# Graph attention on 8 cores: x loaded ahead of the weights, the other q and k weights in two parts, first products reordered, slots laid out anew

## The chip, the cores and the metric

The kernel runs on the 8 cores of one Trainium2 chip. There are 16 samples; each core has two of them (s = 0, 1) and a copy of the weights, and no core talks to another. The metric is the device time in microseconds (us) of the slowest core, from start to end of the program.

## What is computed

Only one layer matters. For each sample, with 512 rows, 512 features and 16 heads of 32:

```python
h = jnp.maximum(_layernorm(x, axis=-1), 0.0)
q = split_heads(h @ Wq.T)
k = split_heads(h @ Wk.T)
v = split_heads(h @ Wv.T)
bias = (adj + adj)[:, None]
a = jnp.einsum('bhnd,bhmd->bhnm', q, k) * scale + bias
p = jax.nn.softmax(a, axis=-1)
o = jnp.einsum('bhnm,bhmd->bhnd', p, v)
out = x + merge_heads(o) @ Wo.T
```

All data are float32. A row whose every score is 0 gives zeros; the kernel handles that in its row factors.

## The kernel before

**Precision.** TensorE multiplies rounded operands (fp32r). So each operand of a projection is split into a rounded "hi" and a remainder "lo", and a product is three parts (hi x hi, lo x hi, hi x lo) of four k-steps each: 12 matmuls of 128x512. Rounding is ScalarE work (`round_...`), the remainder is a subtraction on VectorE or GpSimd (`split_...`).

**Units and slots.** A sample's 16 heads form four chunks of four heads (c = 0 to 3), which is how the columns of the q and k weights are cut: one chunk is 128 columns, 256 KB. A unit g is one head and one block of 128 rows; a chunk has 16 units, both samples 128. The loop over slots treats one unit a step: in slot g TensorE makes the scores of unit g + 2 (`make_scores`, line 625), VectorE adds adj and takes the row maximum (`add_adj_and_max`, line 786), ScalarE takes the exponential (line 949). Units 0 to 7 of a chunk are turned by VectorE in 32x32 blocks (`turn_blocks`, line 798) and 12 transfers from SBUF to SBUF (`exchange`, line 431); units 8 to 15 are transposed by TensorE (line 633) and copied out by ScalarE or VectorE. Then `weigh_v` (line 671) multiplies by v. There are three score banks: scores of unit g wait until unit g - 3 has left VectorE. The ring of probabilities has six places.

**Stacks.** Scores need q and k of a chunk as a stack of 96 rows per head. GpSimd splits `q_raw` and `k_raw` (`split_q`, `split_k`, lines 1102 to 1113), and `fill_stack` (line 444) issues 12 transfers of 128 KB. For chunk 0 of sample 0 q and k come straight from the score banks (`first_qk`, line 542; lines 922, 926, 767, 772).

**Plans.** Everything that is not tied to a unit stands in tables written out by hand. `QK_PLAN[s, c]` has for q and for k: the first slot, how many of the 12 matmuls go into each slot from there, the slot of ScalarE's copy, the slot of GpSimd's split. `V_PLAN`, `O_PLAN`, `NORM_PLAN` and `HT_PLAN` do the same for v, the output product, the second sample's normalisation and its transposes; `BLOCK_LAGS` and `COPIES_BY_VECTOR` place VectorE's turns and copies. Slots -3 to -1 lie ahead of the first unit. The products of q, k, v take turns on two PSUM banks (`bank_freed`): one may start when the product two before it has been copied out.

**The start.** x comes in four tiles of 256 KB, normalised one by one (`row_stats` line 733, `normalise` line 742), transposed by TensorE (line 612), rounded and split. All loads are issued by SyncE (SP) in the order of its program, and it waits in line: what stands behind a wait isn't issued. TensorE fills its waits with products nobody reads (line 680). The weights of chunk 0 are loaded alone (`load_qk`, line 405), rounded (line 891) and split by GpSimd (line 1022); those of chunks 1 to 3 come as one transfer of 768 KB each for q and k, rounded at line 895 and split at lines 756 (q, VectorE) and 1027 (k, GpSimd).

## Time and profile before

| what | value |
|---|---|
| time, median of 2 runs | 217.69 us (217.18 to 218.21) |
| the profiled execution | 217.13 us |
| its span, slowest core (core 2) | 215.4 us |
| spans of all cores | 210.8 to 215.4 us |
| TensorE busy | 200.2 us (93%) |
| VectorE busy | 171.1 us (79%) |
| ScalarE busy | 150.4 us (70%) |
| GpSimd busy | 104.3 us (48%) |

The span runs from the first to the last instruction of a core; the time has 1.7 us more around it. Engines: PE is TensorE's matmul, PEld its weight load, DVE is VectorE, ACT ScalarE, POOL GpSimd, SPq SyncE's queue. A busy share is an average over stages: the waits at the start and at the end lie outside the long middle.

### The profile page before, as it was taken

To read this page: it belongs to the slowest core of one execution; us is meant where nothing else is said; L and a number is where in the kernel's file an instruction comes from. 1 tells how busy PE (TensorE), PEld (TensorE's weight loads), DVE (VectorE), ACT (ScalarE), POOL (GpSimd) and SP (SyncE) were. 2 spreads that over 40 slices of the span, in tenths; PEclk is the share of its full clock that TensorE was granted. 3 is DMA by queue.
4 is the path that set the end of the run, shared out by engine and by line. 5 is a ranking of instruction groups with operands and counts; after the bars stand their busy time and mean duration, and the time that the engine had idled before them with its cause. 6 is when DMAs were issued, how large, how long until landed. Compare 5 with 4: busy or idle time off the path is not lost.

```text
span 215.4 us, 4643 instructions; the slowest of 8 cores (210.8 to 215.4 us)
## 1 busy us (share of the span) xinstructions
PE 200.2 (93%) x1464; PEld 155.6 (72%) x1464; DVE 171.1 (79%) x423; ACT 150.4 (70%) x357; POOL 104.3 (48%) x139
## 2 busy tenths in 40 slices
...
GB/s 111 186 245 266 163 201 207 159 186 207 197 205 67 111 196 190 143 175 169 207 163 207 201 201 203 221 260 206 105 205 201 202 186 177 52 26 208 173 96 188
DMA packets 18504, 38.06 MB, mean 177 GB/s; under 512 B 3760, under 2 KB 4016, under 8 KB 18480
## 3 DMA queue, kind: packets, MB, share of 16 engines
...
## 4 chain that ended last, share of the span: by engine, by line
PE 70%; DVE 10%; ACT 6%; DMA 5%; issue 4%; SPq 4%; DVEq 0%
PE proj_ps L528 18%; PE o_ps L671 12%; PE s_ps L625 11%; PE t_ps L633 9%; PE proj_ps L576 8%; DVE ring L786 4%; DMA rows<-in_x 3%; ACT ring L949 3%; SPq L431 3%; PE proj_ps L600 3%; PE s_ps L542 3%; DVE turned L798 3%; ACT pT L955 2%; DMA swapped<-turned 2%; PE o_ps L680 1%
## 5 line engine op out<-in xcount | busy, mean ns | idle before, releaser
L949 ACT ACTIVATE ring<-ring,neg_max 128x512 f32<-128x512 f32 x128 | 92.1, 721 | 26.4 <-DVE neg_max L786 25.8
L786 DVE CUSTOM_DVE_ANT_0 ring<-s_ps,adj_sb 128x512 f32<-128x512 f32 x128 | 83.8, 675 | 12.4 <-PE s_ps L625 12.2
L625 PE MATMUL s_ps<-qk_stack 96*128 96x512 f32 x128 | 54.1, 445 | 2.8 <-DVE neg_max L786 2.5
L798 DVE STREAM_TRANSPOSE turned<-ring 128x512 f32<-128x512 f32 x64 | 42.5, 693 | 2.3 <-DMA swapped<-turned 2.3
L633 PE MATMUL t_ps<-ident,ring 128*128 128x128 f32 x256 | 38.8, 274 | 1.9 <-ACT pT L955 1.7
L633 PEld LDWEIGHTS t_ps<-ident,ring 128*128 128x128 f32 x256 | 30.9, 140 | 10.6 <-ACT ring L949 2.9
L1089 POOL COPY swapped<-turned 32x1024 f32<-32x1024 f32 x32 | 33.2, 1037 | 3.5 <-POOL qk_parts L1104 0.8
L625 PEld LDWEIGHTS s_ps<-qk_stack 96*128 96x128 f32 x128 | 23.5, 189 | 11.1 <-DVE neg_max L786 6.3
L955 ACT ACTIVATE pT<-t_ps 128x512 f32<-128x512 f32 x38 | 22.4, 589 | 4.5 <-PE t_ps L633 4.3
L949 ACT ACTIVATION_READ_ACCUMULATOR ring<-ring,neg_max 128x1 f32 x128 | 24.5, 191 | 0.0
L803 DVE COPY pT<-t_ps 128x512 f32<-128x512 f32 x26 | 17.9, 690 | 7.7 <-PE t_ps L633 7.3
L1064 POOL TENSOR_TENSOR wq_lo<-oT,wq_hi 128x512 fp32r<-128x512 f32 x3 | 3.8, 1279 | 19.3 <-ACT wq_hi L974 19.3
L1056 POOL TENSOR_TENSOR r_row<-r_small 128x512 f32<-128x512 f32 (+2 forms) x10 | 8.8, 877 | 8.9 <-DVE r_small L814 6.1
L1018 POOL TENSOR_TENSOR rstd<-var_eps,norm_power 128x1 f32<-128x1 f32 x8 | 5.3, 662 | 13.1 <-DVE var_eps L737 13.0
L1111 POOL CAST qk_parts<-k_raw 128x512 fp32r<-128x512 f32 x7 | 4.3, 612 | 14.2 <-DMA qk_stack<-qk_parts 13.8
L733 DVE BATCH_NORM_STATS2 stats<-rows 128x6 f32<-128x512 f32 x8 | 5.5, 690 | 7.0 <-DMA rows<-in_x 7.0
L680 PE MATMUL o_ps<-ident 128*128 128x128 f32 x52 | 9.4, 357 | 1.5 <-POOL ident L1117 1.5
L786 DVE DVE_READ_ACCUMULATOR2_ANT neg_max<- 128x1 f32 x128 | 10.7, 83 | 0.0
L1064 POOL TENSOR_TENSOR oT_lo<-oT,oT_hi 128x512 fp32r<-128x512 f32 x4 | 5.2, 1294 | 11.0 <-ACT oT_hi L974 11.0
L576 PE MATMUL proj_ps<-wv_lo,hT_hi 128*128 128x512 f32 x32 | 9.9, 396 | 0.4 <-DVE wv_lo L762 0.4
L680 PEld LDWEIGHTS o_ps<-ident 128*128 128x128 f32 x52 | 9.0, 270 | 1.5 <-POOL ident L1117 1.5
L821 DVE TENSOR_TENSOR oT<-o_ps,oT 128x512 f32<-128x512 f32 (+2 forms) x10 | 5.6, 561 | 5.4 <-PE o_ps L671 5.4
...
## 6 DMA issues: line engine op xcount, KB each, us to landing
...
rows<-in_x SPq DMA_DIRECT2D x8, 256.0 KB, 5.4
adj_sb<-in_adj SPq DMA_DIRECT2D x8, 256.0 KB, 4.4
v_first<-in_x SPq DMA_DIRECT2D x8, 256.0 KB, 3.4
out<-v_first SPq DMA_DIRECT2D x7, 256.0 KB, 2.4
...
wo_stage<-in_wo SPq DMA_DIRECT2D x4, 256.0 KB, 6.3
```

The lines of the kernel that those rows point to most:

```text
L528: mm = nc.tensor.matmul(out_ps, lhs[part == 1](k), rhs[part == 2](k), start=(i == 0), stop=(i == STEPS - 1))
L576: mm = nc.tensor.matmul(proj_bank("v", s, nt), operands[0][part == 1](k), operands[1][part == 2](k), start=(i == 0), stop=(i == STEPS - 1))
L625: nc.tensor.matmul(s_ps[:, g % (AHEAD + 1), :], stack[:, 0, j, nt * P:(nt + 1) * P], stack[:, 1, j, :], start=True, stop=True).then_inc(sc ...
L633: mm = nc.tensor.transpose(t_bank("p", g)[:, m * P:(m + 1) * P], ring[:, g % RING, m * P:(m + 1) * P], ident[:, :])
L671: mm = nc.tensor.matmul(o_ps[j * HD:(j + 1) * HD, first * P:end * P], v_sb[s][:, m, h * HD:(h + 1) * HD], moving, start=(m == 0), stop=(m ...
L680: nc.tensor.matmul(o_ps[:, 0:P], ident[:, :], ident[:, :], start=True, stop=True)
L786: nc.vector.tensor_tensor_reduce(ring[:, g % RING, :], s_ps[:, g % (AHEAD + 1), :], adj_sb[:, nt, :], -2.0, 3e38, ALU.add, ALU.min, neg_ma ...
L798: nc.vector.transpose(turned_by_unit[:, u], ring[:, g % RING, :]).then_inc(blocks_T, 1)
L803: nc.vector.tensor_copy(pT_of(g), t_bank("p", g)).then_inc(pT_copied, 1)
L949: nc.scalar.activation(ring[:, g % RING, :], ring[:, g % RING, :], ACT.Exp, bias=neg_max[:, g % UNITS:g % UNITS + 1], scale=-1.0, accum_ou ...
L955: nc.scalar.activation(pT_of(g), t_bank("p", g), ACT.Copy).then_inc(pT_copied_act, 1)
L1089: nc.gpsimd.tensor_copy(by_quad[1][quad, r], by_quad[0][quad, r]).then_inc(kept, 1)
```

## The change

- SP loads the four tiles of x first, then the chunk 0 weights of q and k. It waits for x tile 0 instead of tile 2 before it issues Wv.
- The weights of chunks 1 to 3 come in two parts: chunk 1 (256 KB) ahead of the first `fill_stack`, chunks 2 and 3 (512 KB) behind it, each for q and k. ScalarE rounds the second parts in slots 2 and 3, GpSimd splits both of them there (before, VectorE split q's), and TensorE waits for the second part at chunk 2.
- The first sample's adj tiles 1 to 3 and the second sample's x tiles are loaded in another order, behind the second parts.
- The twelve groups of four products that make the first q and k are in another order; those that use the lo weights of k stand last. GpSimd splits the chunk 0 weights only when all four tiles are normalised. VectorE normalises tile 3 ahead of its first split of h.
- All tables of slots have new numbers: q of chunk 1 in slots -2 to 0, k of chunk 1 as 12 products in slot 2, k and q of chunk 2 from slots 3 and 6; statistics of the second sample from slot 5; in the last chunk five copies out of eight by VectorE (units 9, 12, 13, 14, 15) where there were two (units 11, 14), in chunk 5 three where there were four, in chunks 0, 1 and 2 one, four and five where there were two, three and six. In SP's later order some loads, exchanges and stores change places.

```diff
-BLOCK_LAGS = (4, 3, 3, 3, 2, 2, 1, 1)
-
-COPIES_BY_VECTOR = ((2, 3), (1, 2, 6), (0, 1, 2, 4, 6, 7), (0, 1, 2, 4), (1, 2, 4), (1, 2, 4, 5), (0, 2))
-LAST_COPIES_BY_VECTOR = (2, 3, 4, 11, 14)
...
-QK_PLAN = {(0, 1): ((-2, (11, 0, 1), 1, 1), (0, (2, 2, 8), 3, 8)),
...
+BLOCK_LAGS = (4, 3, 2, 2, 2, 2, 1, 1)
+
+COPIES_BY_VECTOR = ((2,), (1, 2, 4, 6), (1, 2, 4, 6, 7), (0, 1, 2, 4), (1, 2, 4), (2, 4, 5), (0, 2))
+LAST_COPIES_BY_VECTOR = (1, 2, 3, 5, 7, 9, 12, 13, 14, 15)
...
+QK_PLAN = {(0, 1): ((-2, (6, 4, 2), 1, 1), (2, (12,), 3, 3)),
+           (0, 2): ((6, (4, 7, 1), 9, 9), (3, (4, 6, 0, 2), 7, 17)),
...
-          (0, 2): (-3, (6, 6), 0),
-          (0, 3): (2, (1, 3, 6, 1, 1), 7),
...
+          (0, 2): (-3, (1, 11), 0),
+          (0, 3): (0, (2, 0, 10), 3),
...
+W_PARTS = ((1, 2), (2, 4))
+W_REST_AT = {'q': 2, 'k': 3}
...
+LAST_PART = {"q": 1, "k": 1}
...
-            def load_qk(k, w, first, last, done):
-                sp.dma_start(staged(k, first, last), w[:, first:last]).then_inc(done, 16)
+            def load_qk(k, w, part):
+                chunks = W_PARTS[part]
+                sp.dma_start(staged(k, *chunks), w[:, slice(*chunks)]).then_inc(w_in[k][part], 16)
+
+            def load_first_qk(k, w):
+                sp.dma_start(staged(k, 0, 1), w[:, 0:1]).then_inc(w_first_in[k], 16)
...
-            load_x(0, 0)
-            load_x(0, 1)
-            load_qk("q", wq, 0, 1, w_first_in["q"])
-            load_x(0, 2)
-            load_x(0, 3)
-            load_qk("k", wk, 0, 1, w_first_in["k"])
-
-            sp.wait_ge(x_in[2], 16)
+            for nt in range(NT):
+                load_x(0, nt)
+            load_first_qk("q", wq)
+            load_first_qk("k", wk)
+
+            sp.wait_ge(x_in[0], 16)
             load_v(0)
             load_v(1)
-            load_qk("q", wq, 1, CHUNKS, w_in["q"])
+            load_qk("q", wq, 0)
             load_adj(0, 0)
+            load_qk("k", wk, 0)
+            fill_stack(0, 0)
+            load_qk("q", wq, 1)
+            load_qk("k", wk, 1)
+            load_adj(0, 1)
             sp.wait_ge(hT_made, NT)
             load_x(1, 1)
-            load_qk("k", wk, 1, CHUNKS, w_in["k"])
-            fill_stack(0, 0)
-            load_adj(0, 1)
-            load_x(1, 2)
-            load_adj(0, 3)
             load_x(1, 0)
             load_adj(0, 2)
             load_wo(0)
             load_x(1, 3)
+            load_adj(0, 3)
+            load_x(1, 2)
...
-                done = (w_first_hi, w_first_lo) if chunk == 0 else (w_hi_done, w_lo_done)
-                pe.wait_ge(done[part][which], 1)
+                if chunk == 0:
+                    pe.wait_ge((w_first_hi, w_first_lo)[part][which], 1)
+                else:
+                    pe.wait_ge((w_hi_done, w_lo_done)[part][which], min(chunk, 2))
...
             first_qk("q", 0, 0)
             transpose_h(0, 2)
             first_qk("k", 0, 0)
-            transpose_h(0, NT - 1)
+            transpose_h(0, 3)
             first_qk("q", 0, 2)
+            first_qk("k", 0, 2)
+            first_qk("q", 1, 0)
+            first_qk("k", 1, 0)
             first_qk("q", 0, 1)
-            first_qk("q", 1, 0)
-            first_qk("k", 0, 2)
-            first_qk("k", 1, 0)
+            first_qk("q", 1, 2)
             first_qk("q", 1, 1)
-            first_qk("q", 1, 2)
+            first_qk("k", 1, 2)
             first_qk("k", 0, 1)
             first_qk("k", 1, 1)
-            first_qk("k", 1, 2)
...
-            split_hT(0, 0)
             normalise(0, 3)
-            split_hT(0, 1)
-            split_hT(0, 2)
-            split_hT(0, 3)
+            for nt in range(NT):
+                split_hT(0, nt)
             split_first_q()
             split_first_k()
             split_wv(0)
             split_wv(1)
-            split_w("q")
+            split_w("q", 0)
...
+                for k, at in W_REST_AT.items():
+                    if slot == at:
+                        round_w(k, 1)
...
+            pool.wait_ge(h_done, NT)
             split_first_w("q")
             split_first_w("k")
-            split_w("k")
+            split_w("k", 0)
             for slot in range(SLOTS + CU + PER):
+                for k, at in W_REST_AT.items():
+                    if slot == at:
+                        split_w(k, 1)
```

SP (SyncE), from its first transfer; `rows` holds x, `turned` Wv, `swapped` the weights of q and k, `qk_stack<-qk_parts` is a stack. Before:

```order
L396 DMA rows<-in_x 128x512 x2
L405 DMA swapped<-in_wq 128x512
L396 DMA rows<-in_x 128x512 x2
L405 DMA swapped<-in_wk 128x512
L409 DMA turned<-in_wv 128x1024 x2
L405 DMA swapped<-in_wq 128x1536
L402 DMA adj_sb<-in_adj 128x512
L396 DMA rows<-in_x 128x512
L405 DMA swapped<-in_wk 128x1536
L444 DMA qk_stack<-qk_parts 32x2x512 x12
L402 DMA adj_sb<-in_adj 128x512
L396 DMA rows<-in_x 128x512
```

After:

```order
L401 DMA rows<-in_x 128x512 x4
L414 DMA swapped<-in_wq 128x512
L414 DMA swapped<-in_wk 128x512
L418 DMA turned<-in_wv 128x1024 x2
L411 DMA swapped<-in_wq 128x512
L407 DMA adj_sb<-in_adj 128x512
L411 DMA swapped<-in_wk 128x512
L453 DMA qk_stack<-qk_parts 32x2x512 x12
L411 DMA swapped<-in_wq 128x1024
L411 DMA swapped<-in_wk 128x1024
L407 DMA adj_sb<-in_adj 128x512
L401 DMA rows<-in_x 128x512 x2
```

The two tiles of x that stood behind Wq's chunk 0 are ahead of it; 512 KB of the weights moved from ahead of the stack to behind it for each of q and k, ahead of adj tile 1.

PE (TensorE), from the first scores of unit 0 in slot -2; `s_ps<-qk_stack` are scores, `proj_ps<-wv` v, `proj_ps<-hT,wq` and `,wk` q and k. Before:

```order
L625 MATMUL s_ps<-qk_stack 128x512
L576 MATMUL proj_ps<-wv_hi,hT_lo 128x512 x2
L576 MATMUL proj_ps<-wv_lo,hT_hi 128x512 x4
L528 MATMUL proj_ps<-hT_hi,wq_hi 128x512 x4
L528 MATMUL proj_ps<-hT_hi,wq_lo 128x512 x4
L528 MATMUL proj_ps<-hT_lo,wq_hi 128x512 x3
L625 MATMUL s_ps<-qk_stack 128x512 x2
L528 MATMUL proj_ps<-hT_lo,wq_hi 128x512
L528 MATMUL proj_ps<-hT_hi,wk_hi 128x512 x2
L625 MATMUL s_ps<-qk_stack 128x512
L528 MATMUL proj_ps<-hT_hi,wk_hi 128x512 x2
L625 MATMUL s_ps<-qk_stack 128x512
```

After:

```order
L636 MATMUL s_ps<-qk_stack 128x512
L587 MATMUL proj_ps<-wv_hi,hT_hi 128x512 x3
L587 MATMUL proj_ps<-wv_hi,hT_lo 128x512 x4
L587 MATMUL proj_ps<-wv_lo,hT_hi 128x512 x4
L537 MATMUL proj_ps<-hT_hi,wq_hi 128x512 x4
L537 MATMUL proj_ps<-hT_hi,wq_lo 128x512 x2
L636 MATMUL s_ps<-qk_stack 128x512
L537 MATMUL proj_ps<-hT_hi,wq_lo 128x512 x2
L537 MATMUL proj_ps<-hT_lo,wq_hi 128x512 x2
L636 MATMUL s_ps<-qk_stack 128x512
L537 MATMUL proj_ps<-hT_lo,wq_hi 128x512 x2
L587 MATMUL proj_ps<-wv_hi,hT_hi 128x512 x2
```

Unit 0's scores come five products of v earlier; units 1 and 2 are no longer together. Still after, the next rows of TensorE:

```order
L636 MATMUL s_ps<-qk_stack 128x512 x2
L587 MATMUL proj_ps<-wv_hi,hT_hi 128x512 x2
L587 MATMUL proj_ps<-wv_hi,hT_lo 128x512 x4
L587 MATMUL proj_ps<-wv_lo,hT_hi 128x512 x4
L537 MATMUL proj_ps<-hT_hi,wk_hi 128x512 x4
L537 MATMUL proj_ps<-hT_hi,wk_lo 128x512 x4
L537 MATMUL proj_ps<-hT_lo,wk_hi 128x512 x4
L636 MATMUL s_ps<-qk_stack 128x512
L537 MATMUL proj_ps<-hT_hi,wk_hi 128x512 x4
L636 MATMUL s_ps<-qk_stack 128x512
```

Between the scores of units 4 and 5 now lie ten products of v and the twelve of k, chunk 1; k of chunk 2 follows at once.

POOL (GpSimd), from the split of the chunk 0 weights. Before:

```order
L1022 TENSOR_TENSOR wq_lo<-swapped,wq_hi 128x512
L1022 TENSOR_TENSOR wk_lo<-swapped,wk_hi 128x512
L1027 TENSOR_TENSOR wk_lo<-swapped,wk_hi 128x1536
L1102 CAST qk_parts<-q_raw 128x512
L1104 TENSOR_TENSOR qk_parts<-q_raw,qk_parts 128x512
L1111 CAST qk_parts<-k_raw 128x512
L1113 TENSOR_TENSOR qk_parts<-k_raw,qk_parts 128x512
```

After:

```order
L1037 TENSOR_TENSOR wq_lo<-swapped,wq_hi 128x512
L1037 TENSOR_TENSOR wk_lo<-swapped,wk_hi 128x512
L1043 TENSOR_TENSOR wk_lo<-swapped,wk_hi 128x512
L1118 CAST qk_parts<-q_raw 128x512
L1120 TENSOR_TENSOR qk_parts<-q_raw,qk_parts 128x512
L1043 TENSOR_TENSOR wq_lo<-swapped,wq_hi 128x1024
L1043 TENSOR_TENSOR wk_lo<-swapped,wk_hi 128x1024
L1127 CAST qk_parts<-k_raw 128x512
L1129 TENSOR_TENSOR qk_parts<-k_raw,qk_parts 128x512
```

The 1536-column split is now 512 columns; two of 1024 columns came in between the split of q and that of k for chunk 1.

## Rows read from the trace of the kernel before

**Rows 1.** Spans and mean TensorE clock of three cores.
```profile
core 2: 215.4 us, clock 0.992
...
core 4: 214.5 us, clock 1.000
...
core 7: 213.8 us, clock 0.990
```

**Rows 2.** Core 2, busy time by engine in stretches; last: granted clock, DMA share, GB/s.
```profile
11.10:15.00 3.90, 3.84 (x20) 3.85 (x21) 3.83 (x8) 1.12 (x2) 3.22 (x4) 0.56 0.95 265
...
31.80:138.00 106.20, 106.09 (x737) 82.80 (x737) 94.91 (x241) 84.44 (x206) 59.95 (x73) 1.00 0.74 180
40.00:66.00 26.00, 25.89 (x185) 20.28 (x183) 25.50 (x66) 20.43 (x50) 13.65 (x18) 1.00 0.78 180
138.00:215.40 77.40, 68.02 (x576) 49.57 (x574) 60.91 (x157) 53.35 (x134) 34.51 (x53) 1.00 0.66 164
```

**Rows 3.** Core 2, timeline of the start: start us, us, engine, line, what.
```profile
1.64 0.43 SPq L405 DMA_DIRECT2D swapped<-in_wq  x1
...
9.55 0.69 DVE L733 BATCH_NORM_STATS2 stats<-rows 128x6 f32<-128x512 f32 x1 [3.50 <-DMA rows<-in_x]
...
14.61 0.87 PE L542 MATMUL s_ps<-hT_hi,wq_hi 128*128 128x256 f32 x4
```

**Rows 4.** Core 4, timeline, the same steps.
```profile
9.46 0.69 DVE L733 BATCH_NORM_STATS2 stats<-rows 128x6 f32<-128x512 f32 x1 [3.46 <-DMA rows<-in_x]
...
13.05 0.37 PE L542 MATMUL s_ps<-hT_hi,wq_hi 128*128 128x256 f32 x1
```

**Rows 5.** Core 7, timeline, unread products ahead of the second transpose, first q product.
```profile
6.83 1.73 PE L680 MATMUL o_ps<-ident 128*128 128x128 f32 x14
...
11.07 0.71 PE L542 MATMUL s_ps<-hT_hi,wq_hi 128*128 128x256 f32 x4
```

**Rows 6.** Core 2, transfers issued from 1.6 to 1.8 us; last: us to landing.
```profile
swapped<-in_wq SPq DMA_DIRECT2D x1, 256.0 KB, 7.0
```

**Rows 7.** Core 4, transfers issued from 1.6 to 1.8 us.
```profile
swapped<-in_wq SPq DMA_DIRECT2D x1, 256.0 KB, 7.2
```

**Rows 8.** Core 2, timeline, VectorE's normalising with and without GpSimd beside it.
```profile
12.03 0.54 DVE L742 TENSOR_SCALAR rows<-rows,mean_var,rstd 128x512 f32<-128x512 f32 x1
...
12.94 1.27 POOL L1022 TENSOR_TENSOR wq_lo<-swapped,wq_hi 128x512 fp32r<-128x512 f32 x1
13.08 1.41 DVE L742 TENSOR_SCALAR rows<-rows,mean_var,rstd 128x512 f32<-128x512 f32 x1
```

**Rows 9.** Waits of TensorE from 29 to 138 us, core 2: us, times, longest.
```profile
PE proj_ps L528 <- ACT v_first L944: 0.9, 1, 0.9
```

**Rows 10.** Core 2, timeline from the end of the first q and k on.
```profile
21.51 0.63 PE L576 MATMUL proj_ps<-wv_hi,hT_hi 128*128 128x512 f32 x2
...
23.13 7.80 SPq L444 DMA_DIRECT2D qk_stack<-qk_parts  x12
...
29.12 0.40 PE L625 MATMUL s_ps<-qk_stack 96*128 96x512 f32 x1
...
32.80 1.08 PE L528 MATMUL proj_ps<-hT_hi,wq_lo 128*128 128x512 f32 x4
...
33.72 0.85 PE L528 MATMUL proj_ps<-hT_lo,wq_hi 128*128 128x512 f32 x3
...
38.99 0.69 DVE L786 CUSTOM_DVE_ANT_0 ring<-s_ps,adj_sb 128x512 f32<-128x512 f32 x1 [0.27 <-PE s_ps L625]
...
41.26 8.22 SPq L444 DMA_DIRECT2D qk_stack<-qk_parts  x12
```

**Rows 11.** Core 2, timeline of GpSimd: the split of q of chunk 1.
```profile
36.94 0.61 POOL L1102 CAST qk_parts<-q_raw 128x512 fp32r<-128x512 f32 x1 [5.27 <-ACT q_raw L933]
37.63 1.30 POOL L1104 TENSOR_TENSOR qk_parts<-q_raw,qk_parts 128x512 fp32r<-128x512 f32 x1
```

**Rows 12.** Core 2, transfers issued from 33.9 to 34.2 us, the seventh behind the stack.
```profile
rows<-in_x SPq DMA_DIRECT2D x1, 256.0 KB, 6.7
```

More of the change, by code:

```diff
@@ L73 @@
+O_PLAN = {(0, 0): (80, (5, 0, 4, 0, 0, 0, 0, 2, 1), 89),
[3 rows of a table added]
+LAST_O_PLAN = {0: (111, 118, 125, 132),
+               1: (119, 120, 120, 132),
+               2: (125, 126, 127, 139),
+               3: (125, 133, 140, 141),
+               4: (126, 128, 141, 146)}
+NORM_PLAN = ((5, 13), (6, 17), (9, 18), (13, 18))
+HT_PLAN = ((16, 16, 18), (18, 18, 21), (18, 21, 22), (22, 22, 23))
 WEIGH_BLOCKS_AT, WEIGH_AT, WEIGH_LAST_AT = 14, 6, 6
 WEIGH_LAST_BLOCKS_AT = 9
-FINISH_AT = {'invert': 3, 'spread': 6, 'copy': 6, 'normalise': 8, 'round': 8}
@@ L77 @@
-FINISH_LAST_AT = {'invert': 4, 'spread': 6, 'copy': 7, 'normalise': 7, 'round': 8, 'split': 9}
-FINISH_LAST_BLOCKS_AT = {'invert': 1, 'spread': 6, 'copy': 7, 'normalise': 10, 'round': 10, 'split': 12}
-ROUND_WO_AT = (63, 67, 76, 85)
+FINISH_AT = {'invert': 3, 'spread': 6, 'copy': 7, 'normalise': 8, 'round': 8}
+FINISH_LAST_AT = {'invert': 3, 'spread': 6, 'copy': 7, 'normalise': 7, 'round': 7, 'split': 10}
+FINISH_LAST_BLOCKS_AT = {'invert': 1, 'spread': 6, 'copy': 7, 'normalise': 10, 'round': 10, 'split': 11}
@@ L174, in graph_attention @@
         w_first_in = {k: sem(f"w{k}_first_in") for k in "qk"}
-        w_in = {k: sem(f"w{k}_in") for k in "qk"}
+        w_in = {k: [sem(f"w{k}_in{part}") for part in range(2)] for k in "qk"}
         wv_in = [sem(f"wv_in{half}") for half in range(2)]
@@ L485, in _ @@
             fill_stack(0, 2)
+            load_wo(1)
             exchange(1)
-            load_wo(1)
             fill_stack(0, 3)
```

66 lines of the change are left out of this document (33 added, 33 removed), and 21 rows, old and new, of tables (O_PLAN, QK_PLAN, V_PLAN).

## The prediction

> **What bounds the kernel now.** I read the cores first, then a table of busy time by stretch, then the timeline of the start. Cores 2, 4 and 7 end at 215.4, 214.5 and 213.8 us [rows 1]; the slowest sets the time. From 31.8 to 138 us TensorE is busy 106.09 of 106.2 us at the full clock [rows 2], and from 29 to 138 its only wait is one of 0.9 us [rows 9]. So through the middle the kernel is TensorE's work, whose amount the change leaves alone: what can move is when it begins, the stalls ahead of 32 us, and stalls that the new slots bring in. From 40 to 66 us VectorE is nearly as full, 25.50 of 26 us [rows 2]: a delay of VectorE there has 0.5 us of cover. After 138 us TensorE is busy 68.02 of 77.4 us [rows 2]; there the engines wait for each other.
>
> The start hangs on x tile 2. In core 2 its statistics begin at 9.55 us, and the first real q product at 14.61, 5.06 later [rows 3]. In core 4 it is 9.46 and 13.05, 3.59 later [rows 4]. The 1.5 us more in core 2 is the clock: after its idle time the granted clock of 11.1 to 15 us is 0.56 of full [rows 2], the 1.2 GHz level for most of it. Core 7 starts its q at 11.07 [rows 5].
>
> **The change, part by part.** I call E the time at which the first q and k are finished, 21.51 us in core 2 [rows 10].
>
> *x ahead of the weights.* Tile 2 stood fourth in SP's row and is third now. In core 2 the third transfer (Wq, issued at 1.64) landed 7.0 later, at 8.6 [rows 3, 6]; in core 4 7.2 later, at 8.8 [rows 4, 7]. If a place in the row keeps its time, tile 2 lands at 8.6 instead of 9.55 (0.9 gained) and at 8.8 instead of 9.46 (0.6 gained). Core 2 idles 0.9 us less, which I take to spare it the low clock: another 1.5. It drops to 215.4 - 2.4 = 213.0, and core 4 sets the time with 214.5 - 0.6 = 213.9. The slowest core gains 1.5. The bounds: nothing, if the low clock hits a core anyway and tile 2 is no earlier; 2.4, in the first rival. Wq's chunk now lands two places later than it did, but its product stands 3.6 us behind tile 2 and needs one rounding, which I take as no longer than a split's 1.27 [rows 8]: covered.
>
> *GpSimd waits for the normalising.* Beside GpSimd's split of Wq a normalise took 1.41 us; without it 0.54 [rows 8]. The split now comes behind all four. TensorE has other products to do in that time, so of the 0.87 I count 0.2 as gained; bounds 0 and 0.87. The lo weights are ready two splits later (2 x 1.27 [rows 8]), and the reordered groups put five others ahead of the first that needs one. Price nothing, and under 0.5 if that cover is too short.
>
> *From E to unit 5.* A 128x512 product takes 0.23 us: four from 32.80 to 33.72 [rows 10]. Before, 30 products of v came ahead of unit 0's scores, which stood at E + 7.6 [rows 10]; now 25, so E + 6.45. The stack allows that: its first three transfers are issued by E + 3.6, and land in 2 to 3 us. Unit 0's exponential and the copy of v behind it come 1.15 us earlier against TensorE's products, and the 0.9 us wait for that copy [rows 9] goes. What is late next there is nothing; TensorE gains 0.9.
>
> Then TensorE has 11 + 6 products to unit 1, 4 to unit 2, 4 to unit 3, none to unit 4, and 22 to unit 5: 47 products and 5 scores at 0.23 put unit 5's scores at E + 18.4. Chunk 2's k is next, and needs the lo part of Wk, which is GpSimd's. GpSimd first splits q of chunk 1. That q is done at E + 12.5, copied by 13.3, split in 2.0 (0.69 to the second instruction, which takes 1.30 [rows 11]), so at 15.3. Then two splits of 1024 columns, each twice the 1.27 of 512 [rows 8]: E + 20.3. TensorE is at k at E + 18.7. It waits 1.6 us. Against the 0.9 gained: 0.7 lost on TensorE's path. The loads must be there too. The seventh tile of 256 KB behind the first stack landed at 33.99 + 6.7 = 40.7 [rows 12], 9.8 us after the stack's issue ended at 30.93 [rows 10]: 1.4 us a tile. Now come two tiles of Wq, two of Wk, one of adj behind the stack's end at E + 9.4: Wk at E + 15.0, adj tile 1 at E + 16.4. ScalarE rounds Wk at about E + 16.5, ahead of GpSimd's turn at 17.8: hidden by 1 us.
>
> VectorE's way: unit 4 waits for adj tile 1 until 16.4, where its scores are there at E + 13. Its own 0.69 [rows 10] and three turns behind it, taken as long each, end at E + 19.2, just when unit 5 arrives. Before, unit 5 began at 38.99, E + 17.5 [rows 10]. So VectorE enters its full stretch 1.5 us later, with one turn more done, 0.9 net; cover 0.5. That makes 0.4. The larger of the two paths counts, not their sum: +0.7. Bounds: -0.9, if GpSimd is as early as TensorE, and +3 if loads are 3 us later (the rival of the late second parts).
>
> The k of chunk 1 is split behind the two parts, by E + 22.3, so the second stack is issued then instead of at E + 19.75 [rows 10]. The scores of its units come some 10 us later: covered; the exchange behind it has about 1 us left by my count.
>
> *Slots from there on.* TensorE waits for nothing until 138 us, so moves there neither gain nor save its time, and can only add. In the last stretch VectorE makes one copy fewer in chunk 5 and three more in the last chunk, where ScalarE is relieved. I count the one copy as -0.4 and the rest as nothing. Bounds -3 (a third of the 9.4 us in which TensorE idles after 138 [rows 2]) and +1.5.
>
> *Sum.* -1.5 - 0.2 + 0.7 - 0.4 = -1.4 us on the profiled execution's 217.13 (span 215.4 and 1.7 around it): 215.7. That execution lies 0.56 under the median of 217.69. I forecast 216.0, half of that offset added.
>
> **The rivals.**
>
> *The start was blocked by the weights themselves.* VectorE waits 3.50 us for tile 2 with only 256 KB of Wq ahead of it [rows 3], and behind Wq the next tile took 0.9. If reading Wq causes the stop, x tiles 2 and 3 land by 6 us, and TensorE's own row is the limit: in core 7 the unread products run from 6.83 for 1.73 [rows 5], then a transpose of 0.5 and as many again of 1.5, so q at 10.5 in every core. Core 7, at 11.07 now, gains 0.6 and ends at 213.2, the others below. The start is worth 2.2 instead of 1.5: 215.3; if the later loads are as quick, TensorE's wait stays GpSimd's. For it: the gap itself. Against it: the gap may belong to the time, when all eight cores read at once. The Trainium skill, HBM Reference, section Specifications, gives each core of a pair about 358 GB/s when both stream; by that tile 2 would be there before 6 us, and the sum would be this rival's.
>
> *The second parts come late; slower than before.* Two weight parts of 512 KB stand ahead of adj tile 1. Place: unit 4 on VectorE and k of chunk 2 on TensorE. At the start VectorE waited 3.50 us for one tile [rows 3]. If such a stop of 3 us falls here, adj lands at E + 19.4 and Wk's lo part, rounded at 19, is done at 21.6; VectorE meets unit 5 at E + 22.0, 3.9 us late less the cover: 3.4 in place of my 0.7. The time is 218.7. It decides, against the gain of 2.1 elsewhere, from adj tile 1 landing 1.8 us later than I have it, E + 18.2. The Trainium skill speaks for it: DMA: Bandwidth & Descriptors, section Latency and other measured facts, says that an access to HBM takes 0.2 us on average and 2 us under high load, and the earlier issue of Wv adds load. No row here separates that.
>
> *The end gets shorter.* Five copies by VectorE in the last chunk, other exchanges and output products take a third of TensorE's 9.4 idle us: 213.0. Against it: the last exchange hangs on VectorE's turns, which the change leaves where they were.
>
> **How the numbers follow.** Forecast 0.5, blocked start 0.17, late second parts 0.2, shorter end 0.13. The range 213.0 to 219.0 takes in the three rivals' values and leaves out their outer ends. Two per cent, about what a measurement of this kernel can tell from no change, is 4.4 us: under 213.3 is faster, over 222.0 slower. Faster holds most of the last rival's chance, 0.11; slower only the far end of late parts, 0.03; within, 0.86.
>
> **What would show it.** In the profile after: x tile 2's statistics in core 2 near 8.6 us (near 6: the first rival), no stretch of low clock ahead of 15 us, no wait of L528 for a copy of v, unit 0's scores 6.45 us behind the first product of v, a wait of 1 to 2 us of TensorE between unit 5's and unit 6's scores that ends with GpSimd's split of Wk, VectorE's wait for adj ahead of unit 4. I am wrong if TensorE's busy middle has other waits of over 1 us, if adj tile 1 comes after E + 18, or if the stretch behind 138 us changes by over 1.5 us.

## The result, and the profile after

The changed kernel takes 219.0 us (median, 217.35 to 222.53), the kernel before on the same chips 217.31. The ratio is 1.008, with a 95% interval of 1.0047 to 1.0113: slower by 0.8%, where I had forecast faster by 0.8%. (Ratios are taken without disturbed runs, so one can differ from the ratio of two medians.)

The profiled execution took 217.94 us. Its cores:

```profile
core 0: 210.9 us, clock 1.000
core 1: 214.9 us, clock 0.984
core 2: 211.7 us, clock 1.000
core 3: 214.5 us, clock 0.992
core 4: 211.6 us, clock 1.000
core 5: 215.2 us, clock 0.992
core 6: 209.9 us, clock 1.000
core 7: 216.2 us, clock 0.992
```

Before, three of the slower cores had 213.8 to 215.4 us [rows 1]. Now four have 209.9 to 211.7, and four 214.5 to 216.2, one of each kind in every pair (0 and 1, 2 and 3, ...). In other executions the even core can be the slow one, and now and then both or none. Cores 7 and 6 are compared from here on.

The start, core 7, timeline (answers to [rows 3 to 5]):

```profile
6.37 0.69 DVE L744 BATCH_NORM_STATS2 stats<-rows 128x6 f32<-128x512 f32 x1
...
11.26 0.63 ACT L902 ACTIVATE wq_hi<-swapped 128x512 fp32r<-128x512 f32 x1 [3.49 <-DMA swapped<-in_wq]
...
12.52 0.72 PE L553 MATMUL s_ps<-hT_hi,wq_hi 128*128 128x256 f32 x4 [1.83 <-ACT hT_hi L929]
```

x tile 2 is read at 6.37 us (6.30 to 7.14 over the cores; 7.33 to 9.55 before). But ScalarE now waits for Wq's chunk 0, until 11.26. In core 6 the same rounding and the first q product come 2.9 and 2.1 us sooner:

```profile
8.32 0.63 ACT L902 ACTIVATE wq_hi<-swapped 128x512 fp32r<-128x512 f32 x1 [0.82 <-DMA swapped<-in_wq]
...
10.40 0.71 PE L553 MATMUL s_ps<-hT_hi,wq_hi 128*128 128x256 f32 x4
```

E is 19.27 us in core 7 and 17.15 in core 6. It was 21.51 in the slowest core before [rows 10]. Next, the transfers behind the first stack and what waits for them, core 7, timeline from 28 us:

```profile
28.59 0.58 SPq L411 DMA_DIRECT2D swapped<-in_wq  x1
...
35.97 1.06 ACT L907 ACTIVATE wq_hi<-swapped 128x1024 fp32r<-128x1024 f32 x1 [2.71 <-DMA swapped<-in_wq]
37.11 2.38 POOL L1043 TENSOR_TENSOR wq_lo<-swapped,wq_hi 128x1024 fp32r<-128x1024 f32 x1 [2.51 <-ACT wq_hi L907]
...
37.64 1.04 ACT L907 ACTIVATE wk_hi<-swapped 128x1024 fp32r<-128x1024 f32 x1
...
37.92 0.69 DVE L799 CUSTOM_DVE_ANT_0 ring<-s_ps,adj_sb 128x512 f32<-128x512 f32 x1 [4.58 <-DMA adj_sb<-in_adj]
...
39.44 2.36 POOL L1043 TENSOR_TENSOR wk_lo<-swapped,wk_hi 128x1024 fp32r<-128x1024 f32 x1
...
41.95 1.67 PE L537 MATMUL proj_ps<-hT_hi,wk_hi 128*128 128x512 f32 x4 [3.85 <-POOL wk_lo L1043]
...
43.84 1.91 PE L537 MATMUL proj_ps<-hT_hi,wk_lo 128*128 128x512 f32 x4
...
47.06 1.08 PE L537 MATMUL proj_ps<-hT_hi,wq_hi 128*128 128x512 f32 x4
```

Read it upwards: TensorE waits 3.85 us for GpSimd's split of Wk, which stands behind its split of Wq. GpSimd could begin the two only when ScalarE had rounded Wq, and ScalarE waited 2.71 us for Wq, whose transfer took 7.4 us. VectorE waits 4.58 us for adj tile 1. Look also at the last three rows. Four products take 1.91 us at 43.84 and 1.08 at 47.06: the clock had fallen. Core 7 by stretches (core 2's were [rows 2]; the fields are those, the third from the end is the granted clock):

```profile
11.10:15.00 3.90, 2.48 (x21) 2.51 (x22) 1.35 (x2) 2.62 (x5) 2.52 (x2) 1.00 0.95 272
...
38.00:41.90 3.90, 0.10 (x1) 0.00 (x0) 3.83 (x10) 3.17 (x7) 3.90 (x3) 1.00 0.88 331
41.90:46.00 4.10, 4.05 (x11) 3.22 (x12) 2.49 (x8) 0.82 (x2) 2.26 (x4) 0.58 0.24 56
46.00:50.00 4.00, 4.00 (x19) 3.29 (x18) 3.84 (x9) 2.08 (x5) 0.66 (x2) 1.00 0.88 207
31.80:138.00 106.20, 102.07 (x709) 79.43 (x708) 91.33 (x233) 83.16 (x202) 64.20 (x75) 0.98 0.74 185
138.00:216.20 78.20, 70.64 (x591) 50.75 (x590) 63.78 (x163) 54.67 (x138) 34.46 (x53) 1.00 0.68 170
```

In the 4.1 us after the wait the granted clock is 0.58 of full, the 1.2 GHz level for most of it: 0.42 x 4.1 = 1.7 us of products lost on top of the wait. (Core 1 is worse: 0.50 over the 5.1 us behind its wait, some 2.6 us lost.) The middle, busy 106.09 us before, is busy 102.07. Behind 138 us TensorE idles 7.6 us, 9.4 before.

Core 6, timeline, the two waits at the same place:

```profile
33.19 0.69 DVE L799 CUSTOM_DVE_ANT_0 ring<-s_ps,adj_sb 128x512 f32<-128x512 f32 x1 [1.98 <-DMA adj_sb<-in_adj]
...
37.31 1.17 PE L537 MATMUL proj_ps<-hT_hi,wk_hi 128*128 128x512 f32 x4 [1.34 <-POOL wk_lo L1043]
```

And core 6 by stretches:

```profile
38.00:42.00 4.00, 4.00 (x19) 3.25 (x18) 3.41 (x10) 1.27 (x5) 2.15 (x3) 1.00 0.33 79
```

After 1.34 us of wait the clock stays at full. The transfers of the two second parts and of Wq's chunk 0, core 7 (answers to [rows 6, 7, 12]; size, then us to landing):

```profile
swapped<-in_wq SPq DMA_DIRECT2D x1, 512.0 KB, 7.4
swapped<-in_wk SPq DMA_DIRECT2D x1, 512.0 KB, 8.0
...
swapped<-in_wq SPq DMA_DIRECT2D x1, 256.0 KB, 8.7
```

In core 6 chunk 0 took 5.7 us, and the second Wk part 5.3:

```profile
swapped<-in_wk SPq DMA_DIRECT2D x1, 512.0 KB, 5.3
...
swapped<-in_wq SPq DMA_DIRECT2D x1, 256.0 KB, 5.7
```

Where the time went, slowest core against slowest core, by the start of VectorE's turn at a unit:

| stretch | before, core 2 | after, core 7 | difference |
|---|---|---|---|
| start of the span to E | 21.5 | 19.3 | -2.2 |
| E to unit 48 (chunk 3) | 75.7 | 79.9 | +4.2 |
| unit 48 to the end | 118.2 | 117.0 | -1.2 |
| span | 215.4 | 216.2 | +0.8 |

E to unit 48 was 75.7 to 75.8 us in all eight cores before. After, it is 76.2 to 76.6 in the fast core of each pair, and 79.6 to 80.6 in the slow one.

### The profile page after: what moved, and what is told of

It is laid out like the page before. It is cut to its first block, busy times and chain, and to the rows that moved or that the text cites. A ratio compares the mean times of both kernels' runs of the same rounds, so it can differ in the third digit from the quotient of the medians.

```text
span 216.2 us, 4651 instructions; the slowest of 8 cores (209.9 to 216.2 us)
## 1 busy us (share of the span) xinstructions
PE 200.3 (93%) x1464; PEld 154.7 (72%) x1464; DVE 169.6 (78%) x424; ACT 149.9 (69%) x358; POOL 106.1 (49%) x141
## 4 chain that ended last, share of the span: by engine, by line
PE 65%; SPq 11%; DMA 10%; DVE 6%; issue 3%; POOL 2%; ACT 1%; DVEq 0%; POOLq 0%
PE proj_ps L537 16%; PE o_ps L682 12%; PE s_ps L636 11%; PE t_ps L644 10%; DMA swapped<-in_wq 7%; SPq L440 6%; PE proj_ps L587 5%; PE proj_ps L611 4%; SPq L453 3%; DMA swapped<-turned 3%; PE s_ps L553 3%; DVE turned L811 2%; DVE ring L799 2%; PE t_ps L654 1%; PE s_ps L611 1%
## 5 line engine op out<-in xcount | busy, mean ns | idle before, releaser
L799 DVE CUSTOM_DVE_ANT_0 ring<-s_ps,adj_sb 128x512 f32<-128x512 f32 x128 | 83.6, 675 | 16.9 <-PE s_ps L636 12.2
L636 PE MATMUL s_ps<-qk_stack 96*128 96x512 f32 x128 | 53.5, 446 | 1.2 <-DVE neg_max L799 1.0
L816 DVE COPY pT<-t_ps 128x512 f32<-128x512 f32 x27 | 18.6, 689 | 9.9 <-PE t_ps L644 9.6
L967 ACT ACTIVATE pT<-t_ps 128x512 f32<-128x512 f32 x37 | 21.6, 583 | 0.3
L1072 POOL TENSOR_TENSOR r_row<-r_small 128x512 f32<-128x512 f32 (+2 forms) x10 | 8.7, 873 | 11.1 <-DVE r_small L827 5.8
L537 PE MATMUL proj_ps<-hT_hi,wk_hi 128*128 128x512 f32 x28 | 9.2, 417 | 3.8 <-POOL wk_lo L1043 3.8
L986 ACT ACTIVATE wq_hi<-oT 128x512 fp32r<-128x512 f32 (+2 forms) x6 | 2.9, 490 | 10.1 <-DVE oT L834 10.1
L587 PE MATMUL proj_ps<-wv_hi,hT_hi 128*128 128x512 f32 x32 | 9.7, 399 | 0.0
L587 PE MATMUL proj_ps<-wv_lo,hT_hi 128*128 128x512 f32 x32 | 9.2, 395 | 0.4 <-DVE wv_lo L775 0.4
L691 PE MATMUL o_ps<-ident 128*128 128x128 f32 x52 | 8.0, 319 | 1.5 <-POOL ident L1133 1.5
L1120 POOL TENSOR_TENSOR qk_parts<-q_raw,qk_parts 128x512 fp32r<-128x512 f32 x7 | 9.1, 1299 | 0.6
L1129 POOL TENSOR_TENSOR qk_parts<-k_raw,qk_parts 128x512 fp32r<-128x512 f32 x7 | 9.1, 1293 | 0.6
```

The source lines that it names most:

```text
L537: mm = nc.tensor.matmul(out_ps, lhs[part == 1](k), rhs[part == 2](k), start=(i == 0), stop=(i == STEPS - 1))
L587: mm = nc.tensor.matmul(proj_bank("v", s, nt), operands[0][part == 1](k), operands[1][part == 2](k), start=(i == 0), stop=(i == STEPS - 1))
L636: nc.tensor.matmul(s_ps[:, g % (AHEAD + 1), :], stack[:, 0, j, nt * P:(nt + 1) * P], stack[:, 1, j, :], start=True, stop=True).then_inc(sc ...
L799: nc.vector.tensor_tensor_reduce(ring[:, g % RING, :], s_ps[:, g % (AHEAD + 1), :], adj_sb[:, nt, :], -2.0, 3e38, ALU.add, ALU.min, neg_ma ...
L816: nc.vector.tensor_copy(pT_of(g), t_bank("p", g)).then_inc(pT_copied, 1)
L967: nc.scalar.activation(pT_of(g), t_bank("p", g), ACT.Copy).then_inc(pT_copied_act, 1)
```

## The experiments

Line numbers are the changed kernel's. Each ratio is to the kernel before, with its 95% interval. "Behind the stack" means after the first `fill_stack` in SP's row.

**The start alone, and its reverse.** The kernel before with the new order of the first loads:

```diff
-            load_x(0, 0)
-            load_x(0, 1)
+            for nt in range(NT):
+                load_x(0, nt)
             load_qk("q", wq, 0, 1, w_first_in["q"])
-            load_x(0, 2)
-            load_x(0, 3)
             load_qk("k", wk, 0, 1, w_first_in["k"])
 
-            sp.wait_ge(x_in[2], 16)
+            sp.wait_ge(x_in[0], 16)
```

> Kernel before with only the start order of loads of the change (four tiles of x, Wq, Wk, wait for x tile 0). Theory: tables and parts as before, so no new wait in the middle; the late cores' first products of v come at 19.3 instead of 19.5 to 21.5, time 216.3, ratio 0.995. Rival (chunk 0's weights late): ratio 0.999 to 1.003.

215.57 us, 0.9922 (0.9876 to 0.9968). In the profiled execution, at 218.77 us one of the two longest, x tile 2 is read at 6.1 to 7.6 us in all cores and E is 16.9 to 19.0; what made it long lies behind E. The wait for the copy of v stays at 0.86 us. The start gains, by itself, 1.7 us (0.8%). The changed kernel with the start of before (the same change reversed):

> Changed kernel with the start order of loads of before (x0, x1, Wq chunk 0, x2, x3, Wk chunk 0, wait for x tile 2, then Wv). Theory (x first gains at the start, about 1.5 us in the slowest core, and the loss lies later): x tile 2 comes at 7.3 to 9.5 us instead of 6.3 to 7.1, the first products of v in the late cores 1 to 2 us later, time 220.3, ratio 1.014. Rival (the weights of chunk 0, now last, cost the late cores as much as x gains them): under 0.5 us of difference, ratio 1.006 to 1.010.

220.76 us, 1.0175 (1.0102 to 1.0249). In core 5, VectorE, timeline:

```profile
10.12 0.69 DVE L746 BATCH_NORM_STATS2 stats<-rows 128x6 f32<-128x512 f32 x1 [4.11 <-DMA rows<-in_x]
```

The stop of [rows 3] is back, and E is up to 22.07. So the start is worth about 0.8% to 1% in either kernel, and the rest of the change costs more than that: 1.6%, from 0.9922 to 1.008.

**What stops x tile 2.** The changed kernel, run once, with adj tile 0 third in the row, where the kernel before had Wq (adj tile 0's load behind Wv goes):

```diff
-            for nt in range(NT):
-                load_x(0, nt)
+            load_x(0, 0)
+            load_x(0, 1)
+            load_adj(0, 0)
+            load_x(0, 2)
+            load_x(0, 3)
...
-            load_adj(0, 0)
```

> The changed kernel with adj tile 0 third in SP's first row: x tiles 0 and 1, adj tile 0, x tiles 2 and 3, then Wq and Wk. One look at when VectorE starts the statistics of x tile 2. If before's stop of 3.5 us for x tile 2 came from reading the weights (all 16 samples' cores read the same 256 KB at once), a tile that each core reads for itself does not cause it, and x tile 2 comes at most one place (0.7 us) later than in the changed kernel: 6.5 to 7.8 us in all cores. If it came from the place in the row or from the time of the transfer, x tile 2 comes at 8 to 9.5 us in several cores, as before. Whole time: up to 1 us above the changed kernel with the first, 1.5 to 2.5 with the second.

x tile 2 is read at 7.38 to 8.23 us, between my two answers. One tile more ahead of it costs 1.3 us in the mean of the cores (7.88 against 6.58 in the changed kernel), not the 0.7 I wrote. Core 0:

```profile
8.05 0.69 DVE L746 BATCH_NORM_STATS2 stats<-rows 128x6 f32<-128x512 f32 x1 [1.68 <-DMA rows<-in_x]
```

VectorE waits 1.68 us here and 2.27 in the worst core, not 3.5, and no core is past 8.3, where half of them were past 8.9 before. That leans to the weights as the cause; one execution, of 219.8 us, does not settle it.

**Second parts ahead of the stack.** The changed kernel with

```diff
             load_qk("k", wk, 0)
-            fill_stack(0, 0)
             load_qk("q", wq, 1)
             load_qk("k", wk, 1)
+            fill_stack(0, 0)
```

> Changed kernel, but both second parts are issued ahead of the first stack instead of behind it. Theory (in the late cores the loads behind the stack come late, the rest of the wait is GpSimd's q split standing ahead of k's): the wait of the late cores falls to the 1.3 to 1.9 us of the others, and VectorE's wait for adj tile 1 of 4.3 to 4.7 us shortens by over 2; unit 0's scores stay 6.5 us behind the first product of v; time 216.9, ratio 0.998. Rival (the 1 MB gets in the way of the stack, which is why it was put behind): the stack lands later, unit 0's scores move by 1 to 3 us, ratio 1.01 or more.

214.56 us, 0.9876 (0.9811 to 0.9941). Core 7:

```profile
39.09 1.17 PE L537 MATMUL proj_ps<-hT_hi,wk_hi 128*128 128x512 f32 x4 [1.34 <-POOL wk_lo L1043]
```

The wait is 1.34 us in all eight cores, no engine waits for a second part or for adj, and E to unit 48 is 75.8 to 76.2. Unit 0's scores stay at E + 6.47. The gain on the changed kernel is 4.4 us, twice the 2.1 that I expected, as I had left out the clock: in core 7 the wait is 2.5 us shorter and the 1.7 us of low clock are gone. Two loads moved take 2% off: the late landing is the loss.

**k before q.** The changed kernel with the second parts behind the stack, Wk first in loading, rounding and splitting:

```diff
-W_REST_AT = {'q': 2, 'k': 3}
+W_REST_AT = {'k': 2, 'q': 3}
...
-            load_qk("q", wq, 1)
             load_qk("k", wk, 1)
+            load_qk("q", wq, 1)
```

> Changed kernel, but the second part of Wk (chunks 2 and 3) is loaded, rounded and split ahead of that of Wq. Theory (the loss is TensorE's wait for the lo part of Wk ahead of k of chunk 2): GpSimd has that part 2.4 us earlier, so the wait falls from 3.5 to 3.8 us to about 1.4 in the cores whose loads come late and from 1.3 to 1.9 to nothing in the others; time about 2.4 us under the changed kernel, 216.6, ratio to before 0.997. Rival (the other numbers in the tables of slots cost it): the wait shrinks, but it was cover for something else, and the time moves by under 0.5 us, ratio 1.006 to 1.009.

215.84 us, 0.994 (0.9892 to 0.9988). TensorE's wait ends with ScalarE's copy of v now: 0.95 us in four cores, 1.1 to 2.96 in the others, where that copy stands in ScalarE's row behind its waits for the second parts. The longest, core 2:

```profile
40.59 1.19 PE L537 MATMUL proj_ps<-hT_hi,wk_hi 128*128 128x512 f32 x4 [2.96 <-ACT v_first L956]
```

The four products behind it take 1.19 us: the clock was still full. Cores 4 and 6, on the other hand, wait almost the same time, 1.94 and 1.96 us, and only core 6 pays for it with the clock (third from the end: 1.00 and 0.64):

```profile
38.20:42.20 4.00, 4.00 (x17) 3.31 (x18) 3.93 (x11) 1.92 (x5) 3.92 (x3) 1.00 0.44 168
```

```profile
38.20:42.20 4.00, 3.97 (x11) 3.13 (x12) 3.93 (x11) 1.86 (x5) 3.92 (x3) 0.64 0.74 221
```

This run also shows what late loads cost on VectorE's side. Core 1:

```profile
36.92 0.69 DVE L799 CUSTOM_DVE_ANT_0 ring<-s_ps,adj_sb 128x512 f32<-128x512 f32 x1 [4.20 <-DMA adj_sb<-in_adj]
...
38.43 1.19 PE L537 MATMUL proj_ps<-hT_hi,wk_hi 128*128 128x512 f32 x4 [0.95 <-ACT v_first L956]
```

VectorE has adj at E + 18.3 there (17.9 in core 5), TensorE waits 0.95 us, and unit 48 comes at E + 76.9 and 76.7. In cores 0 and 3, with the same wait of TensorE and adj at E + 16.5 to 16.7, it comes at 75.5 and 75.6. Not all of this need be adj's: ScalarE waits for the second Wk part too, 1.94 and 2.03 us in cores 1 and 5, under 0.6 in cores 0 and 3.

**adj tile 1 first.** The changed kernel with

```diff
+            load_adj(0, 1)
             load_qk("q", wq, 1)
             load_qk("k", wk, 1)
-            load_adj(0, 1)
```

> The changed kernel with adj tile 1 ahead of the two second weight parts, all still behind the first stack. Theory (the late weights cost, by TensorE's wait for GpSimd's split; VectorE's wait for adj is covered by it): VectorE's wait for adj tile 1 falls from 2 to 4.6 us to under 1, the weights land 1 to 1.5 us later, TensorE's wait for GpSimd grows from 3.5 to 3.85 to about 4.5 to 5.3 us in the late core of each pair, and the kernel is 0.5 to 1.5 us slower than the changed one: 219.5 to 220.5, ratio 1.011 to 1.017. Rival (VectorE's wait for adj tile 1 is what costs, since it enters its full stretch late): 1 to 3 us faster than the changed kernel, ratio 0.995 to 1.003.

219.35 us, 1.0107 (1.0064 to 1.015). Core 1:

```profile
33.14 0.69 DVE L799 CUSTOM_DVE_ANT_0 ring<-s_ps,adj_sb 128x512 f32<-128x512 f32 x1
...
43.05 1.19 PE L537 MATMUL proj_ps<-hT_hi,wk_hi 128*128 128x512 f32 x2 [5.30 <-POOL wk_lo L1043]
```

VectorE's wait is under 0.5 us, TensorE's is 3.0 to 5.3 us, and nothing is gained. In the changed kernel VectorE's wait for adj, on which I had put the break-even, was covered by TensorE's longer one; k_first, where TensorE's is short, puts what it hides at 1.4 us at most.

**Both edits, and the next wait.** Second parts ahead of the stack and k before q:

```diff
-W_REST_AT = {'q': 2, 'k': 3}
+W_REST_AT = {'k': 2, 'q': 3}
...
-            fill_stack(0, 0)
-            load_qk("q", wq, 1)
             load_qk("k", wk, 1)
+            load_qk("q", wq, 1)
+            fill_stack(0, 0)
```

> The changed kernel with the second weight parts issued ahead of the first stack (parts_ahead) and, in SP's row, ScalarE's rounding and GpSimd's splits, k before q. In parts_ahead all eight cores kept a TensorE wait of 1.34 us for GpSimd's split of Wk, which stood behind Wq's split of 2.4 us. Theory (two separate causes: the loads' lateness and GpSimd's order): Wk is ready 2.4 us sooner, so this wait ends; what is late next is the PSUM bank of k of chunk 2, freed by ScalarE's copy of v, as in k_first, about 0.95 us. So 0.4 us less than parts_ahead's 214.6: 214.2, ratio about 0.985. Rival (the two edits remove the same wait, and GpSimd's q split, now later, holds k of chunk 1 or q of chunk 2): a TensorE wait of over 1.3 us stays somewhere before 66 us, 214.6 to 215.5, ratio 0.988 or more.

214.14 us, 0.9868 (0.9832 to 0.9904). The wait is 0.95 us in every core and ends with the copy of v. With that copy one slot earlier as well:

```diff
-          (0, 3): (0, (2, 0, 10), 3),
+          (0, 3): (0, (2, 0, 10), 2),
```

> As `both`, and ScalarE copies v of chunk 3 out one slot earlier (slot 2 instead of 3), so that the bank of k of chunk 2 is free sooner. Theory: TensorE then has no wait from unit 0's scores to 138 us; it gains the 0.95 us of `both` and nothing else: 213.3, ratio about 0.981. Rival: the copy, earlier in ScalarE's row, delays the exponential of the unit behind it by about 0.6 us, or its own wait for the product of v holds ScalarE's row: a wait of similar size stays and the time is that of `both` within 0.3 us.

214.12 us, 0.9888 (0.9846 to 0.9929). The wait is gone in all cores, and the time is the same: the rival had the time right, but not its reason, since no wait of that size stayed. The units tell why. In core 7 the scores of unit 6 come 1.2 us sooner (E + 19.6, 20.8 in `both`), but VectorE takes them only 0.2 us sooner (21.1, 21.3). Unit 8 comes to VectorE at E + 25.1 (25.4 in `both`), unit 16 at 33.9 (34.1 to 34.2), unit 20 at 39.4 to 40.0 (39.3 to 39.8), unit 48 at 75.6 to 76.4 (75.5 to 75.9). TensorE's earlier products meet a full VectorE. Core 7 of `both_v`, one stretch (VectorE is the third busy time):

```profile
40.00:66.00 26.00, 25.21 (x179) 18.32 (x178) 25.39 (x66) 20.88 (x51) 13.86 (x19) 1.00 0.75 174
```

**Wv later.** The kernel of `both`, SP waiting for Wq's chunk 0 ahead of Wv:

```diff
-            sp.wait_ge(x_in[0], 16)
+            sp.wait_ge(w_first_in["q"], 16)
```

> The kernel of `both`, where SP waits for Wq's chunk 0 instead of x tile 0 before it issues Wv and all that is behind it. In `both` the first q product started at 10.2 to 12.4 us, latest in cores where ScalarE waited 2.5 to 3.3 us for Wq's chunk 0, issued at 2.58. Theory (Wq is late in one core of a pair because Wv's 1 MB, issued from 3.5 us on, shares the queues and the memory with it): Wq lands 1 to 2 us sooner in those cores, the first q product starts at 10.2 to 10.9 us in all cores, and E is 17.0 to 17.6 everywhere; 1 to 1.5 us off the slowest cores: 213.0, ratio about 0.981. Rival (the first six loads of the two cores compete among themselves, and Wv has no part in it): Wq is as late as in `both`, the time no better, 214.1 to 215, since Wv comes 5 us later and may be late for v at E.

219.47 us, ratio 1.0004 (0.9946 to 1.0063). The profiled execution, 221.78 us, was the longest of twelve. In it ScalarE waits over 2.5 us for Wq's chunk 0 in one core instead of three, but core 2 is as late as ever (3.11 us). The first stack, behind Wv in SP's row, is late: TensorE waits for it 2.7, 3.6 and 6.1 us in three cores. Core 4:

```profile
29.94 0.79 PE L636 MATMUL s_ps<-qk_stack 96*128 96x512 f32 x1 [6.11 <-DMA qk_stack<-qk_parts]
```

So neither time came (213.0 and 214.1 to 215 were expected): I had left out what stands behind Wv. Why one core of a pair gets Wq late stays open.

**GpSimd's wait for the normalising.** The kernel of `both` with

```diff
-            pool.wait_ge(h_done, NT)
```

> The kernel of `both` without GpSimd's wait for the normalising of all four tiles. One look. Theory (my term of 0.2 us for this wait): a normalise beside GpSimd's split takes 1.41 instead of 0.54 us in the cores where Wq lands early, and E comes 0.2 to 0.87 us later there, counted from x tile 2's statistics; in cores where Wq lands late the split comes behind the normalising anyway, and nothing changes. Rival: Wq lands behind the normalising in all cores now, and the wait is worth nothing anywhere: E less the first q product stays 6.75.

In core 4, whose Wq was early, VectorE and GpSimd meet again:

```profile
9.92 1.27 POOL L1037 TENSOR_TENSOR wq_lo<-swapped,wq_hi 128x512 fp32r<-128x512 f32 x1
9.99 1.50 DVE L753 TENSOR_SCALAR rows<-rows,mean_var,rstd 128x512 f32<-128x512 f32 x1 [0.44 <-POOL rstd L1033]
```

There E is 7.56 us behind the first q product, with the wait 6.75; in two more cores 7.08 and 7.13. In the five others it stays 6.75, four of them with a late Wq and among these the two slowest: the whole took 213.66 us, once. The wait is worth 0.3 to 0.8 us, in cores that don't set the time.

**The copies by VectorE.** The kernel of `both` with `BLOCK_LAGS`, `COPIES_BY_VECTOR` and `LAST_COPIES_BY_VECTOR` of the kernel before:

```diff
-BLOCK_LAGS = (4, 3, 2, 2, 2, 2, 1, 1)
+BLOCK_LAGS = (4, 3, 3, 3, 2, 2, 1, 1)
...
-LAST_COPIES_BY_VECTOR = (1, 2, 3, 5, 7, 9, 12, 13, 14, 15)
+LAST_COPIES_BY_VECTOR = (2, 3, 4, 11, 14)
```

> The kernel of `both` with the block lags and the copies by VectorE of the kernel before (two copies instead of five in the last chunk, four instead of three in chunk 5, two, three and six instead of one, four and five in chunks 0 to 2). One look, read by VectorE's turn at a unit, counted from E. In `both` unit 96 comes to VectorE at E + 137.0 to 140.0, unit 127 36.9 us behind it and the end 18.2 behind that; before 38.4 and 17.1. Theory (the new copies move 1.2 us from the units to the tail, and are worth about 0.3 us in sum): unit 96 to unit 127 about 38, unit 127 to the end about 17.3. Rival (the new slots of the output products and exchanges make both differences): both stay as in `both`, 36.9 and 18.2. Ahead of unit 48, VectorE's two and six copies in chunks 0 and 2 make the full stretch longer by 0.3 to 1 us.

215.05 us, once. Unit 96 to unit 127 takes 36.2 us (mean of the cores; 36.9 in `both`), the end comes 18.8 behind (18.2): the opposite sign of my theory, and no net effect. Nor from unit 48 to the end, where chunk 5 (units 80 to 95) lies too: 117.3 against 117.4 us. What the new copies do bring lies earlier: unit 48 is at E + 76.3 to 77.2 with the old ones, 75.5 to 75.9 with the new.

## Why the prediction was wrong, step by step

**What bounds the kernel.** Right in the main: E and the stalls ahead of 42 us made the difference. But I took the middle for TensorE's work alone, with VectorE nearly full. `both_v` takes a wait of 0.95 us off TensorE and gains nothing: there it is VectorE's work.

**x ahead of the weights: right in sign, wrong in its working.** x tile 2 came at 6.3 to 7.1 us, not 8.6 to 8.8: the row did not keep its time by places, and the first rival was right on the tile. But I called Wq's landing "covered". It landed 8.1 to 8.7 us after its issue in the slow core of each pair, and became the thing that q waits for (first q product at 12.52 in core 7; the rival had 10.5). The two misses together left 1.7 us for the start, near the 1.5 of the sum by luck. The clock of 11.1 to 15 us, 0.56 in [rows 2], was 1.00, as I took it to be.

The Trainium skill's HBM Reference, section Specifications, which that rival drew on, gives each core of a pair about 358 GB/s when both stream. The trace disagrees. Core 6 and then core 7 after, by stretches (the last two fields are the DMA share and GB/s):

```profile
7.00:9.00 2.00, 2.00 (x18) 1.81 (x18) 1.90 (x5) 1.13 (x2) 0.78 (x1) 1.00 1.11 341
...
28.00:36.00 8.00, 7.97 (x35) 6.21 (x33) 4.61 (x11) 5.06 (x10) 5.44 (x4) 1.00 0.88 300
```

```profile
7.00:9.00 2.00, 2.00 (x21) 2.00 (x20) 1.86 (x8) 0.60 (x1) 0.78 (x1) 1.00 0.96 86
...
28.00:36.00 8.00, 8.00 (x36) 6.43 (x36) 2.10 (x6) 3.09 (x8) 1.90 (x2) 1.00 0.81 177
```

Core 7's queues are nearly as busy as core 6's, 96% and 81%, and move a quarter and 0.6 of its bytes. The measurement decides: core 7 had far less than that share, and if the two cores start together, which the traces do not show, the pair moved 427 and 477 GB/s.

**GpSimd waits for the normalising: right in size by luck.** In the cores that set the time E stood 6.75 us behind the first q product, 6.90 to 6.99 before: 0.2. But the wait did not do it. In no_hwait the late cores keep their 6.75 without it, and so do those of x_first_alone, which never had it: where Wq lands late, GpSimd splits it behind the normalising anyway. The wait is worth 0.3 to 0.8 us in the other cores.

**From E to unit 5.** Unit 0's scores at E + 6.45: measured 6.47. Unit 5's at E + 18.4: measured 18.4. The wait for the copy of v went, as said. TensorE's wait for GpSimd's split of Wk was forecast at 1.6 us and is 1.34 where nothing is late. In the fast core of each pair the whole step is right: 0.5 to 0.9 us lost, +0.7 forecast; adj tile 1 read at E + 16.0 to 16.6, 16.4 forecast.

**The step that failed is the landing of the second parts.** I took 1.4 us a tile, from one transfer in one core [rows 12], for all cores. In the slow core Wk landed at E + 18.0 instead of 15.0 (core 7; 15.4 to 16.0 in the fast cores), so TensorE's wait was 3.85 us and not 1.6, and the term of +0.7 measured +4.2; adj tile 1 was read at E + 18.65, past the break-even of 18.2 that the second rival named. That rival, at 0.2, is what happened: it gave 218.7 us, and 219.0 was measured. Its wait was sized well (Wk's lo part done at E + 22.5; it had 21.6). But it, too, put the break-even on VectorE's side, where adj_first shows that nothing is to be gained while TensorE waits longer, and it missed a term: behind the wait of 3.85 us TensorE's clock was low. So 218.7 is close to 219.0 partly by luck. Core 7 loses against core 6 up to unit 48: 2.5 us more wait and 1.7 of clock, 4.2 together, 3.7 measured (core 6 has 0.6 us of small waits behind it, core 7 0.3).

**Later slots.** -0.4 was forecast, -1.2 measured in the slowest core, within the bounds. The reason given, one copy fewer in chunk 5, is not borne out: old_copies shows no net effect of the copies behind unit 48. In the two slowest cores most of the -1.2 lies between units 48 and 96 (63.0 us before, 61.9 after), where the cores of one execution differ by 2.3 us among themselves, so it may be no effect at all. Over all cores unit 127 comes sooner behind unit 96 (36.9 us after, 38.4 before, means), and the end later behind unit 127 (18.3 against 17.4). Here the clock has a part that I had not looked at. Core 0 before:

```profile
185.00:189.00 4.00, 2.59 (x10) 1.50 (x8) 4.00 (x10) 2.56 (x6) 1.52 (x3) 1.00 0.01 2
189.00:193.00 4.00, 3.88 (x13) 3.04 (x13) 2.77 (x10) 3.79 (x11) 3.31 (x6) 0.57 0.87 199
```

TensorE has 2.59 us of work in four, and then a clock of 0.57. The clock falls so in four cores before (0, 1, 6 and 7, from 189 to 192 us on); the slowest, core 2, is not among them. They take 39.2 to 39.5 us from unit 96 to 127, the four others 37.0 to 37.9. Core 0 after:

```profile
189.00:193.00 4.00, 4.00 (x21) 2.94 (x21) 3.54 (x13) 3.75 (x11) 3.36 (x6) 1.00 0.87 197
```

No core after has it, which by that difference is 0.9 of the 1.5 us that the mean falls. Which slot does that, and what does the rest, was not tried.

**The sum.** Forecast: -1.5 - 0.2 + 0.7 - 0.4. Measured in the slowest core: -2.2 + 4.2 - 1.2 = +0.8. All terms but one are within 1 us. The one that isn't rests on a landing time, and I gave its lateness a chance of 0.2, although [rows 3] already showed a tile that kept VectorE waiting 3.50 us, and [rows 3 to 5] cores whose q began at 11.07 to 14.61.
